# A recurrence feeding a router and experts: one wait, one reduction, the projection's pieces and the W2 loads changed

### What does this kernel compute?

```python
def scan(x, h0, Wx, Wh):                      # x (2, 512, 128), h0 (2, 128)
    xp = jnp.einsum('bld,de->ble', x, Wx)
    def step(h, xt):
        h_new = jnp.tanh(xt + h @ Wh)
        return (h_new, h_new)
    _, hs = jax.lax.scan(step, h0, jnp.swapaxes(xp, 0, 1))
    return jnp.swapaxes(hs, 0, 1)

def ffn(x, Wr, br, W1, b1, W2, b2):           # 8 experts, 128 -> 384 -> 128
    expert_idx = jnp.argmax(x @ Wr + br, axis=-1)
    onehot = jax.nn.one_hot(expert_idx, 8, dtype=x.dtype)
    h = jax.nn.gelu(jnp.einsum('bsd,edh->bseh', x, W1) + b1, approximate=False)
    y = jnp.einsum('bseh,ehd->bsed', h, W2) + b2
    return jnp.einsum('bsed,bse->bsd', y, onehot)

out = x + ffn(scan(x, cond, Wx, Wh), Wr, br, W1, b1, W2, b2)
```

### What was edited?

VectorE's `lo` waits for the state alone (at the first step for `head`'s rounding, which is made behind the state); the wait for the estimate is gone. The maximum over the router's candidates moves from slot 0 to slot 1, behind that step's `lo`. A piece of the projection has 64 output features and 32 tokens, where it had 128 features and 16 tokens; there are still four of them. W2 is loaded in six transfers, where it was three.

```diff
-        w2_loaded = [sem(f"w2_loaded_{i}") for i in range(LOADS)]
+        w2_loaded = [sem(f"w2_loaded_{i}") for i in range(2 * LOADS)]
...
-            for i in range(LOADS):
-                sp.dma_start(W2_sb[:, load_part(i)], W2[:, load_part(i)]).then_inc(w2_loaded[i], 16)
+                sp.dma_start(W1_sb[:, load_part(i, LOADS)], W1[:, load_part(i, LOADS)]).then_inc(w1_loaded[i], 16)
+            for i in range(2 * LOADS):
+                sp.dma_start(W2_sb[:, load_part(i, 2 * LOADS)], W2[:, load_part(i, 2 * LOADS)]).then_inc(w2_loaded[i], 16)
...
-                    if (s - S_W2) % (PIECES // LOADS) == 0:
-                        act.wait_ge(w2_loaded[(s - S_W2) // (PIECES // LOADS)], 16)
+                    if (s - S_W2) % (PIECES // (2 * LOADS)) == 0:
+                        act.wait_ge(w2_loaded[(s - S_W2) // (PIECES // (2 * LOADS))], 16)
...
             def split_state(t, q, s):
-                dve.wait_ge(s_ready, t + 1)
+
                 if t:
-                    dve.wait_ge(e_ready, t)
+                    dve.wait_ge(s_ready, t + 1)
                 else:
                     dve.wait_ge(h_ready, 1)
                 low_part(columns(lo, q, s), state[:, 0, :], columns(hi, q, s), 0).then_inc(lo_ready, 1)
...
                                                    ALU.is_equal, ALU.mult).then_inc(route_step, 1)
+                elif s == 1:
                     dve.wait_ge(route_step, 3 * c + 2)
                     nc.vector.tensor_reduce(first[:, :], cand[:, :], mybir.AxisListType.X, ALU.max)\
                       .then_inc(route_step, 1)
-                elif s == 1:
                     dve.wait_ge(route_step, 3 * c + 3)
...
             def project_x(c, q, i):
-                own = slice(i * N // QUARTERS, (i + 1) * N // QUARTERS)
-                nc.tensor.matmul(pre[:, q, own], Wx_up[:, :], x_of(c)[:, own], start=(i == 0), stop=True,
-                                 skip_group_check=True)\
-                  .then_inc(xp_made, 1)
+                rows, tokens = divmod(i, 2)
+                rows = slice(rows * D // 2, (rows + 1) * D // 2)
+                own = slice(tokens * N // 2, (tokens + 1) * N // 2)
+                nc.tensor.matmul(pre[rows, q, own], Wx_up[:, rows], x_of(c)[:, own], start=(i % 2 == 0), stop=True,
+                                 skip_group_check=True).then_inc(xp_made, 1)
```

More of the change, by code:

```diff
@@ L210, in mask_of, with load_part @@
             return (mask[:, 0:HALF * N], z[:, 0, 0:HALF * N])[half].rearrange("p (e n) -> p e n", n=N)
-        def load_part(i):
-            return slice(i * E * H // LOADS, (i + 1) * E * H // LOADS)
+        def load_part(i, parts):
+            return slice(i * E * H // parts, (i + 1) * E * H // parts)
         @block.sync
@@ L218, in _ @@
             for i in range(LOADS):
-                sp.dma_start(W1_sb[:, load_part(i)], W1[:, load_part(i)]).then_inc(w1_loaded[i], 16)
-            for i in range(LOADS):
-                sp.dma_start(W2_sb[:, load_part(i)], W2[:, load_part(i)]).then_inc(w2_loaded[i], 16)
+                sp.dma_start(W1_sb[:, load_part(i, LOADS)], W1[:, load_part(i, LOADS)]).then_inc(w1_loaded[i], 16)
+            for i in range(2 * LOADS):
+                sp.dma_start(W2_sb[:, load_part(i, 2 * LOADS)], W2[:, load_part(i, 2 * LOADS)]).then_inc(w2_loaded[i], 16)
             sp.dma_start(x_sb[:, :, :], xT).then_inc(x_loaded, 16)
```

### What did one profiled run look like?

One profiled execution on the slowest core, in us unless ns is written; L12 is line 12 of the kernel. 1 busy time (PEld: TensorE's weight loads), 2 busy tenths in 40 slices (PEclk: granted clock), 3 DMA queues, 4 the chain that ended last, 5 costly groups with the idle time before them and its releaser, 6 DMA issues.

```text
span 359.7 us, 14348 instructions
## 1 busy us (share of the span) xinstructions
PE 342.8 (95%) x5239; PEld 296.1 (82%) x5239; DVE 171.2 (48%) x1442; ACT 219.6 (61%) x1711; POOL 1.1 (0%) x15
## 2 busy tenths in 40 slices
PE   4789999999999999999999999999999999999987
PEld 3569888898888889888898888879888888887866
DVE  2774545344454444445354454444445353554543
ACT  5986566565665656666565666656666665656641
POOL 1000000000000000000000000000000000000000
DMA  7400000000000000000000000000000000000000
GB/s 282 160 0 3 3 5 4 2 7 4 5 3 6 2 3 6 3 5 3 6 2 5 5 2 7 2 3 6 2 6 3 6 2 5 6 3 6 2 5 5
DMA packets 3893, 5.37 MB, mean 15 GB/s; under 512 B 2608, under 2 KB 2864, under 8 KB 3824
## 3 DMA queue, kind: packets, MB, share of 16 engines
q1 hardware_dynamic: 3680, 4.40, 3.6%
q10 hardware_dynamic: 144, 0.07, 0.1%
HBM read 3.94 MB, written 0.52 MB: 12 GB/s over the span
## 4 chain that ended last, share of the span: by engine, by line
PE 89%; ACT 6%; issue 2%; DVE 1%; DMA 1%; DVEq 0%
PE z L501 19%; PE y L511 18%; PE early L472 18%; PE pre L459 17%; PE pre L453 8%; PE early L469 3%; ACT hi L257 2%; PE z L484 2%; PE mask L528 2%; ACT state L251 1%; ACT W_pair L287 1%; PE z L528 1%; ACT W_pair L291 1%; PE z L532 1%; PE z L519 1%
## 5 line engine op out<-in xcount | busy, mean ns | idle before, releaser
L330 DVE CUSTOM_DVE_ANT_0 lo<-state,hi 128x2 f16<-128x2 f32 x512 | 85.7, 167 | 171.1 <-ACT state L251 144.0
L257 ACT ACTIVATE hi<-early 128x2 f16<-128x2 f32 x511 | 91.4, 179 | 123.9 <-PE early L472 121.3
L469 PE MATMUL early<-xp,ident_up 128*128 128x2 f16 x511 | 96.1, 188 | 6.8 <-DVE Wr_pair L335 0.6
L459 PE MATMUL pre<-hi,Wh_pair 128*128 128x2 f16 x1022 | 98.9, 167 | 0.0
L459 PE MATMUL pre<-lo,Wh_low 128*128 128x2 f16 x511 | 93.9, 184 | 2.0 <-DVE extreme L330 1.7
L472 PE MATMUL early<-head,Wh_pair 128*128 128x2 f16 x510 | 92.7, 182 | 0.9 <-ACT head L253 0.7
L253 ACT ACTIVATE head<-pre 128x2 f16<-128x2 f32 x511 | 86.9, 170 | 0.0
L251 ACT ACTIVATE state<-pre 128x2 f32<-128x2 f32 x512 | 81.0, 158 | 3.4 <-PE pre L459 2.5
L472 PEld LDWEIGHTS early<-head,Wh_pair 128*128 128x128 f16 x510 | 54.0, 106 | 31.0 <-ACT head L253 0.9
L469 PEld LDWEIGHTS early<-xp,ident_up 128*128 128x128 bf16 x511 | 65.7, 129 | 11.8 <-ACT hi L257 8.9
L459 PEld LDWEIGHTS pre<-hi,Wh_pair 128*128 128x128 f16 x1022 | 71.4, 109 | 0.0
(11 more groups left out here) (68 smaller groups left out, 248.0 us busy)
## 6 DMA issues: line engine op xcount, KB each, us to landing
W_sb<-in_W_dram SPq DMA_DIRECT2D x6, 512.0 KB, 6.6
out_dram<-y_sb SPq DMA_DIRECT2D x16, 32.0 KB, 1.5
x_sb<-in_xT_dram SPq DMA_DIRECT2D x1, 480.0 KB, 9.4
b_sb<-in_bias_dram SPq DMA_DIRECT2D x1, 128.0 KB, 9.1
head_x_sb<-in_head_x_dram SPq DMA_DIRECT2D x1, 96.0 KB, 2.2
head_h_sb<-in_head_h_dram ACTq DMA_DIRECT2D x1, 65.0 KB, 2.4
small_sb<-in_small_dram SPq DMA_DIRECT2D x1, 8.0 KB, 8.6
```

The lines of the kernel that those rows point to most:

```text
L257: nc.scalar.activation(columns(hi, q, s), early[:, 0, :], ACT.Tanh, scale=1 / PRE).then_inc(e_ready, 1)
L330: return nc.vector.tensor_tensor_reduce(out=out, in0=v, in1=v_hi, scale=UP, scalar=0.0, op0=ALU.subtract, op1=ALU.max, accum_out=extreme[: ...
L459: return nc.tensor.matmul(columns(pre, q, s), weights, state_part, start=False, stop=True, skip_group_check=True)
L469: nc.tensor.matmul(early[:, 0, :], ident_up[:, :], columns(xp16, q, s), start=True, stop=False)
```

### How long did it take before?

| | |
|---|---|
| time, median of 3 | 361.29 us (361.12 to 361.87) |
| the profiled execution's own time | 361.86 us |
| its span | 359.7 us |
| PE busy | 342.8 us (95%), 5239 matmuls |
| PEld busy | 296.1 us (82%) |
| ACT busy | 219.6 us (61%) |
| DVE busy | 171.2 us (48%) |
| chain that ended last | PE 89%, ACT 6%, issue 2% |
| granted clock | 1.00 |

### What did the forecast say?

A recurrence (state, low part, three TensorE products, next state) was taken as the bound: 512 steps of about 0.64 us, 329 us. Pieces, wait and W2 loads gave 361.3 - 3.0 - 1.3 - 0.2 = 356.8 us, range 353.6 to 359.8.

### Did it help?

Change in run time: -2.5%.

| | before | after |
|---|---|---|
| time, median | 361.35 us (361.12 to 361.87) | 352.11 us (351.76 to 353.03) |
| ratio, 95% interval | | 0.9746 (0.9725 to 0.9767) |
| span of the profiled execution | 359.7 us | 349.6 us |
| instructions | 14348 | 13839 |
| first to last state | 342.4 us | 333.5 us |

The kernel is 9.2 us faster. The two profiled executions differ by more, 361.86 and 351.76 us: one was the slowest of its kernel's runs and the other the fastest. These are the lines of the page of after that answer to those told of before.

What follows compares the result with a forecast made beforehand.

Steps and rivals of the forecast that it cites:

- the dropped wait: VectorE's low part in two or three crowded steps per chunk: 0.04 us less each, about 1.3 us with the regular steps.
- each regular step: Recurrence steps without extra work: dropping the second wait was to save perhaps 1 ns in each.
- slower case of 363.5 us: 64-column float32 pieces take as long as now, late masks hold TensorE's queue 0.15 us in 15 chunks; slower, chance 0.06.
- The projection's pieces: TensorE, steps beside a piece: half the weight columns bring a piece to about 0.3 us, saving 14 x 0.21 = 3.0 us.
- The maximum: Router, second step: moving it behind the low part ends a 0.05 us delay, the third step gives it back; nothing net.
- the later masks: Router's masks: made some 0.13 us later with the one-hot vector, so the third step gives back about what the move gains.
- W2 in six loads: Loading of W2: six loads remove a wait of about 0.2 us, once.

### Why the time fell by twice what was predicted

The direction was right and the size was not: 352.1 us was measured, 356.8 us predicted, and the range ended at 353.6.

**The main cause: the dropped wait.** Without the wait for the estimate, and with nothing else changed, the kernel took 354.0 us instead of 361.25: 7.25 us of the 9.2. The prediction gave this term 1.3 us. It had found the mechanism (the low part follows the state by 0.25 us instead of 0.19 where the estimate runs close ahead of it) and mis-sized it in two ways.

- It counted two or three such steps per chunk; the trace has 87, nearly six per chunk: two beside the projection, three at the GELUs, and one behind the maximum in slot 1. They were 4.5 us of late low parts. With the wait dropped these 87 steps together took 3.4 us less. Most of what didn't come back lay in steps where TensorE was held by a projection piece anyway: slot 4 of each chunk stayed at 0.83 us.
- It left out a second effect altogether: 11 steps in which VectorE is late by a further 0.12 to 0.42 us, 3.4 us together. With the wait dropped all but 0.14 us of that is gone, and these 11 steps took 3.2 us less. The prediction has no term for them.

The prediction also allowed perhaps 1 ns for each regular step; these took as long with the wait as without it (0.646 us in the median). And its own terms do not give its 1.3 us: two or three steps at 0.04 us in 15 chunks are 1.2 to 1.8 us, and 1 ns in the other steps nearly 0.5 us more. Its slower case of 363.5 us leaves out the gains of the wait and of the loads, with which it would be 362.

That a late release is what costs, and not the instruction, was shown by keeping the wait but for the estimate one step older, which has been made long before: 355.4 us, with as many instructions as before. Of the 1.4 us by which that is over 354.0 us, the steps hold 0.8 us (three of the 11 delays are left, 0.7 us of late low parts), and the rest lies behind the last state.

What recurs in ten of these 11 steps is, by all that the trace shows, the fetch of VectorE's instructions; no run changed the fetch, so this rests on times and counts. The pages count the packets that bring instructions, here one of the two queues that carry them, in the kernel before and in the changed one:

```profile
q14 instruction: 28, 0.23, 0.2%
```

```profile
q14 instruction: 24, 0.20, 0.2%
```

A packet has 8192 bytes, and four packets went with the 512 waits: 128 instructions to a packet. The 1976 VectorE instructions and the 1716 ScalarE instructions in the trace of before would fill 15 and 13 such packets, together the 28. Counted in VectorE's instructions, ten of the 11 delays stand 125 to 130 apart, or 256 to 257. (The eleventh is the first step of chunk 1, where VectorE enters another part of its program.) And a packet of this queue starts 0.6 to 1.1 us behind each of those ten late low parts, though there is only one in some 12 us. Five more places on the same count have no late low part, and in the changed kernel, whose packets still come, none has. The Trainium skill (Runtime: NRT & Kernel Launch, section Instruction fetch mechanics) says that an engine's instructions are fetched in blocks of 256 and that the cost of crossing a block is mostly hidden. The packets here hold 128, and the cost was hidden in the changed kernel but not in the one before, where it came to some 3 us.

**The projection's pieces.** Predicted 3.0 us: a piece's two loads should hold 0.3 us instead of 0.50, and 0.21 us of a chunk's excess of 0.26 us should go with that. With the pieces alone the kernel was 1.5 us faster (2.1 us from the first to the last state). The two loads did come to 0.29 us. What failed is the step from there to the excess, which was 0.34 us a chunk (slots 3 to 6 over 0.644 us) and fell by only 0.14. A single load took 218 ns in the median instead of 326, so two thirds and not half. The Trainium skill (TensorE: Matmul & The Clock Gate, section LDWEIGHTS) has a load's time proportional to its columns; this trace does not bear that out for float32. And where four mask products stood ahead of a piece, in slot 3, the step became longer, 0.80 us instead of 0.74, since the 64-column load did not overlap with the products ahead of it, nor the next load with it. Further, part of the excess that the prediction gave to the pieces was the low part's: in slot 5, 0.04 us went with the wait alone. What the pieces give shows fully only together with the dropped wait: slot 4 went from 0.83 us to 0.69 with the pieces alone, stayed at 0.83 with the wait dropped alone, and reached 0.65 with both.

**The maximum.** Predicted neutral, and it is: with it put back into slot 0 the changed kernel took 352.5 us, within the scatter of 352.1. But the argument was wrong at both ends. The maximum had not delayed the low part in slot 1; the wait behind it had. And the later masks did not make slot 3 longer; the pieces had.

**W2 in six loads.** Predicted to take away 0.2 us of waiting. There was no such wait. The long step at that place (0.85 us) was one of the 11 in which VectorE was held up, its low part 0.41 us behind the state; with the wait for the estimate dropped and W2 still in three loads, that step took 0.64 us. Nothing is left for the loads to have given.

**The sum.** The two parts alone make 7.25 + 1.5 = 8.8 us of 9.2; the rest is within the scatter, or in slot 4.

### What carries over to other kernels?

A wait that is implied by another is not free on an engine in a latency-bound loop: it can be an instruction of its own, and it costs when its release comes only just before the one that matters. Drop it, or point it at something long done. Size such an effect by counting the steps that show it over the whole run (the distance from one pass of the loop to the next, for every pass), not from one stretch, and do not pass over the few outliers: eleven of 512 were a third of the gain here. And before the clock is ruled out, look whether a printed 1.00 rests on a record (see the next section).

### What did the runs show of the hardware that was not expected?

- With both waits, VectorE's low part started 0.32 us after the estimate or 0.19 us after the state, whichever came later (0.37 us after the estimate where the maximum stood ahead), though the estimate took 0.18 us and its release came ahead of the state's. The 0.14 us between the estimate's end and the low part is the price of a wait instruction that is released late: in the trace it starts 0.04 us after the estimate's end, takes 0.02 us, and the low part starts 0.11 us after its start. A single wait was followed by its operation within 0.03 us (state to low part in a regular step).
- A piece's float32 load of 64 columns took 218 ns, one of 128 columns 326 ns (medians). The load behind the longer one started 0.15 to 0.21 us ahead of its own matmul, the load behind the shorter one 0.004 us ahead.
- The views print a granted clock of 1.00 for all of both kernels, but that is not a measurement for most of the run. In the trace of the changed kernel the clock's record has two entries only: 1.00 (the level of 2.4 GHz) from 344.1 us, 6.3 us behind the last state, and 0.50 (1.2 GHz) from 350.9 us, behind the last instruction. For the time before it holds nothing, and for the kernel before it holds nothing at all. Within 0.3 us of the first entry the pace of the weight loads changes. Two lines of the changed kernel's timeline, of 16 loads each, from before and from behind that place:

```profile
342.28 0.88 PEld L502 LDWEIGHTS z<-hm_hi,W_pair 128*128 128x128 f16 x16
...
344.87 0.52 PEld L512 LDWEIGHTS y<-gm_hi,W_pair 128*128 128x128 f16 x16
```

The timeline of before has the same change without a record of the clock:

```profile
354.38 0.88 PEld L511 LDWEIGHTS y<-gm_hi,W_pair 128*128 128x128 f16 x16
...
356.37 0.54 PEld L511 LDWEIGHTS y<-gm_hi,W_pair 128*128 128x128 f16 x16
```

The matmuls of these passes follow each other by 0.053 us before the change and by 0.029 us behind it, a ratio of 1.8, near that of the two levels. TensorE had run passes with few gaps ahead of it (it was busy all of the 2 us before 344). During the recurrence the passes stood 0.053 us apart in the median, the slower pace. So TensorE ran the recurrence at the lower level as far as the pace can tell; this is an inference, as no entry covers that time.

The end depends on when the pace changes. With the wait dropped alone, and in the changed kernel, the record starts 5.9 and 6.3 us behind the last state, and the end took 9.7 and 9.8 us; with the older estimate it was 7.3 and 10.2 us. In the other three profiles, which have no record, the pace changed 8.3 to 8.8 us behind the last state, and the end took 10.7 to 10.9 us. One of those three is the changed kernel with only the maximum back in slot 0. So the 1.1 us between the ends of before and after is counted to no edit, and why the clock rises where it does stays open.
